# Layer 3 slots straight behind the ranks and chunks of 4, 3, 3; layer 1 statistics over two turns, fills moved

## The diff under test

Seven edits:

- The chunks of layer 3's experts become a table that all four engines use, `CHUNKS3`: 4, 3, 3 tiles for each expert, and 3, 3, 4 for the last. There are 24 chunks as before.
- At the last turn of layer 1's attention, TensorE waits for the free score banks and runs 6 fills ahead of `weighted(15)` and 2 ahead of `output_tokens(15)`. The 29 fills behind become 24.
- 9 fills in place of 4 ahead of the mixture's `turn(0)`.
- `features2(0)` comes ahead of `attended(7)`.
- VectorE, layer 1: `moments_of(middle)` comes to turn 0 behind `split(0)`, the roots and the drain to turn 1 straight behind `split(1)`.
- VectorE, layer 3: `slots(5)` comes from turn 15 (behind `output(14)`) to turn 14, straight behind `take_ranks(5)` and ahead of `projected(13)`.

```diff
+        CHUNKS3 = [(ex, i, n) for ex in range(NE3) for i, n in (
+            ((0, TPG), (TPG, 3), (ST3 - 3, 3)) if ex < NE3 - 1 else ((0, 3), (3, 3), (ST3 - TPG, TPG)))]
...
                             values(b + 1)
                             natural(b + 1, 1)
+                        if b == B - 1:
+                            pe.wait_ge(s.free, 2 * B)
+                            warm_array(6, 4)
                         weighted(b)
                         if b + 1 < B:
                             turned(b + 1)
+                    warm_array(2, 4)
                     output_tokens(B - 1)
...
                 gates(0, first=True)
-                warm_array(4, 0)
+                warm_array(9, 0)
                 turn(0, first=True)
...
                             features(g + 1)
+                        else:
+                            features2(0)
                         if g == 0:
                             layer3_keys(1)
                         attended(g)
-                        if g == NG - 1:
-                            features2(0)
                         weight_transposes(g)
...
-                chunks = [(ex, i, min(TPG, ST3 - i)) for ex in range(NE3) for i in range(0, ST3, TPG)]
+                chunks = CHUNKS3
...
             narrow_attention(1, narrow, g1)
-            warm_array(29, 0)
+            warm_array(24, 0)
...
             def from_slots():
-                q = 0
-                for ex in range(NE3):
-                    for i in range(ST3):
-                        if i % TPG == 0:
-                            q += 1
-                            pool.wait_ge(e.o_read, e3["o_read"] + q)
-                        if i % TPG == 0:
-                            pool.wait_ge(k3.numbered, LOAD_OF[q - 1] + 1)
+                for q, (ex, start, n) in enumerate(CHUNKS3):
+                    pool.wait_ge(e.o_read, e3["o_read"] + q + 1)
+                    pool.wait_ge(k3.numbered, LOAD_OF[q] + 1)
+                    for i in range(start, start + n):
                         nc.gpsimd.indirect_dma_start(
...
                         split(b)
+                        if b == 0:
+                            moments_of(middle)
+                        if b == 1:
+                            first_root(middle)
+                            for _ in range(3):
+                                better_root(middle)
+                            nc.vector.drain().then_inc(stats_ready, 1)
...
                             output(b - 1)
-                        if b == 1:
-                            moments_of(middle)
-                            first_root(middle)
-                            for _ in range(3):
-                                better_root(middle)
-                            nc.vector.drain().then_inc(stats_ready, 1)
...
                             output(b - 1)
-                        if b == B - 1:
-                            slots(NB3 - 3)
...
                             take_ranks((b - 4) // 2, bank[5][:, 384:456])
+                        if b == B - 2:
+                            slots(NB3 - 3)
                         if b:
                             projected(b - 1)
```

## The computation

```python
tau = mean - jnp.sqrt(jnp.clip(delta, 0.0))          # entmax15 over 16 logits
z = jnp.einsum('btd,dr->btr', xb, Win) * gate        # cp_mumoe, twice, with a gelu between
return jnp.einsum('btr,or->bto', z, Wout)
```

```python
C = int(math.ceil(K * S / E * CAP_FACTOR))           # 1280 rows for each expert here
cum = jnp.cumsum(onehot, axis=0) - 1                 # a token's place in its expert
keep = loc < C
buf = jnp.zeros((E, C + 1, h), x.dtype).at[e_flat, l_flat].set(xk)
a, g = jnp.split(jnp.einsum('ech,ehf->ecf', inp, W_in), 2, axis=-1)
out_e = jnp.einsum('ecf,efh->ech', jax.nn.gelu(a, approximate=False) * g, W_out)
y = (gathered * gates[..., None]).sum(axis=1)
```

## Where the time went without the edit

| | |
|---|---|
| median of 3 runs | 1208.15 us (1197.87, 1212.84, 1208.15) |
| the profiled execution | 1193.64 us, of which the span is 1191.8 |
| mean granted clock of TensorE | 0.925 |
| busy share of the span | PE 87%, DVE 63%, ACT 42%, POOL 30% |
| chain that ended last | PE 64%, DVE 18%, issue 5%, ACT 5%, DMA 4% |

### One profiled run, no edit

The page is one execution under the profiler, slowest core; times in us unless marked ns, Lnnn a source line. Parts: engine busy times, 40 slices in busy tenths (PEclk is TensorE's granted clock), DMA queues, the critical chain, the costliest instruction groups (busy, mean ns, idle before and its releaser), DMA issues.

```text
span 1191.8 us, 17698 instructions
## 1 busy us (share of the span) xinstructions
PE 1034.5 (87%) x6334; PEld 621.4 (52%) x6334; DVE 754.7 (63%) x2234; ACT 495.0 (42%) x953; POOL 359.9 (30%) x406
## 2 busy tenths in 40 slices
PE   9999999985789988999999999999999872699960
PEld 6356666663444435345766566666454441366650
DVE  2657676788776668765876666556676765434324
ACT  2655555553344442553234333332544430354524
POOL 0060000012422366103342412003326646166660
PEclk7999999985699999899999999999999985799995
DMA  7083000030000002000006333440000001501016
GB/s 188 11 289 110 1 1 1 1 79 10 1 2 2 1 1 113 1 0 1 2 3 143 72 72 73 99 102 15 1 10 29 29 28 43 192 32 34 32 39 219
DMA packets 36871, 62.01 MB, mean 52 GB/s; under 512 B 6033, under 2 KB 21112, under 8 KB 35954
## 3 DMA queue, kind: packets, MB, share of 16 engines
q1 hardware_dynamic: 32178, 52.40, 16.1%
q0 software_dynamic: 4608, 8.50, 2.2%
HBM read 40.47 MB, written 21.45 MB: 52 GB/s over the span
## 4 chain that ended last, share of the span: by engine, by line
PE 64%; DVE 18%; issue 5%; ACT 5%; DMA 4%; another core or an unknown queue 2%; POOL 1%; SPq 0%; DVEq 0%; POOLq 0%; ACTq 0%
PE bank L1164 7%; PE bank L579 6%; PE bank L482 5%; PE bank L439 5%; PE bank L1180 5%; PE bank L1226 4%; PE bank L642 3%; PE bank L410 3%; PE bank L468 2%; PE bank L475 2%; ACT att L1402 2%; PE bank L1237 2%; DVE nmax L2125 2%; DVE xw L2004 2%
## 5 line engine op out<-in xcount | busy, mean ns | idle before, releaser
L1164 PE MATMUL bank<-big_b 128*128 128x512 f32 x288 | 135.8, 596 | 0.0
L2125 DVE TENSOR_REDUCE nmax<-bank 128x16 f32<-128x1024 f32 x64 | 78.3, 1224 | 57.6 <-PE bank L585 32.5
L1726 POOL TENSOR_SCALAR xn<-xw,mean,rstd 128x128 f32<-128x128 f32 x62 | 49.4, 807 | 189.4 <-DVEq L2702 90.0
L1623 ACT ACTIVATE att<-bank 128x512 f32<-128x512 f32 (+1 forms) x72 | 42.9, 596 | 135.0 <-PE bank L1164 132.5
L1900 POOL DMA_INDIRECT expert_outs<-big_a,big_b x80 | 77.7, 972 | 69.8 <-DVE big_a L2776 47.7
L1180 PEld LDWEIGHTS bank<-big_b,att 128*128 128x128 f32 (+1 forms) x576 | 72.9, 191 | 31.6 <-issue 20.1
L2639 DVE TENSOR_TENSOR att<-att,bank 128x512 f32<-128x512 f32 (+1 forms) x72 | 49.2, 683 | 58.1 <-PE bank L1180 55.2
L1887 POOL DMA_INDIRECT expert_rows<-xw,big_b x64 | 63.2, 988 | 66.9 <-DVEq L2223 50.2
L1180 PE MATMUL bank<-big_b,att 128*128 128x128 f32 (+1 forms) x576 | 77.9, 278 | 3.3 <-DVE xw L2004 2.1
L1402 ACT ACTIVATE att<-bank 128x1024 f32<-128x1024 f32 x64 | 62.0, 1021 | 44.5 <-PE bank L621 44.5
L2004 DVE SCALAR_TENSOR_TENSOR xw<-bank,tg,xw 128x128 f32<-128x128 f32 (+2 forms) x80 | 42.9, 536 | 58.3 <-PE bank L482 43.0
(11 more groups left out here) (423 smaller groups left out, 2190.8 us busy)
## 6 DMA issues: line engine op xcount, KB each, us to landing
big_a<-gates SPq DMA_DIRECT2D x14, 1024.0 KB, 9.8
expert_rows<-big_b SPq DMA_DIRECT2D x1, 5240.0 KB, 19.6
expert_outs<-big_b SPq DMA_DIRECT2D x1, 4096.0 KB, 31.5
big_a<-expert_outs SPq DMA_DIRECT2D x6, 512.0 KB, 8.5
big_a<-expert_rows SPq DMA_DIRECT2D x1, 2620.0 KB, 15.3
big_a<-in_mask SPq DMA_DIRECT2D x2, 1024.0 KB, 11.6
big_b<-in_w_in SPq DMA_DIRECT2D x1, 2048.0 KB, 8.0
out<-xw SPq DMA_DIRECT2D x8, 256.0 KB, 2.5
```

Source lines behind the costliest of these rows:

```text
L1164: mm = nc.tensor.matmul(bank[2 * (n % 3) + k][:, :], w13[:, k, c * 128:(c + 1) * 128], xnT_all[:, g * GW:(g + 1) * GW], start=True, stop=True)
L2125: nc.vector.tensor_reduce(nmax[:, j], psum[:, 2048:3072].rearrange("p (h t) -> p h t", t=T), AX.X, MAX, negate=True).then_inc(s.free, 1)
```

## Measured

Faster: a run takes 0.59% less time than it did.

The changed kernel takes 1194.05 us in the median of 22 runs (1187.67 to 1202.62), the kernel before 1201.56 in the median of 22 (1191.29 to 1212.84). The ratio is 0.9941, with a 95% interval of 0.9916 to 0.9966: 7.1 us faster, where 18.7 were forecast and where rival 1 had 8. The profiled execution has a span of 1186.5 at a mean clock of 0.933. Lines of the changed kernel are 2 or 3 higher for VectorE than before and 2 or 6 higher for TensorE.

A forecast was written before the change was run, and what follows sets the result against it. TensorE was taken as the bound on average (64% of the chain), each edit worth the last-ending wait in its stretch. Terms -3.6 - 2.4 - 1.6 - 0.5 - 4.1 - 6.5 = -18.7 took the median from 1208.15 to 1189.5 us; range 1176 to 1207.

The forecast's parts named there:

- rival 1: Layer 3: late signals stay tied to POOL's bursts' ends, or exist only in recorded executions; -8 in all, 1200; chance 0.28.
- Statistics over two turns, -3.6: Layer 1's attention: VectorE's small operations spread over turns 0 and 1, so turn 1 falls from 10.96 to 7.28 us.
- Fills at the attention's end, -2.4: Layer 1: fills moved into idle time, the other 24 at full clock end before the tiles are ready; bounds -2.9 and +1.1.
- Rival 4: Fills in layer 1 don't hold the clock: +1.1 for -2.4, 0 for -1.6; in all -13.6, 1194.5; chance 0.07.
- Nine fills ahead of turn(0), -1.6: muMoE's start: five more fills fit in 1.53 us idle, and the clock then stays up; bounds 0 to -2.4.
- features2(0), -0.5: Similarity's last turn: 0.66 us of transposes go into 0.67 of TensorE's idle time; bounds 0 to -0.6.
- slots(5), -4.1: Layer 3's attention end: earlier slots bring the last logits, slots(7) and last eight DMAs 4.1 us sooner; bounds -2.1 and +0.85.
- The stretched burst: Layer 3's slots: VectorE locking GpSimd out of a shared port would stretch POOL's burst, +0.2 for one blocked operation.
- Chunks, -6.5: Layer 3's experts: 4, 3, 3 shortens seven periods by 0.7 each and the last expert by 1.5; bounds -11 and +5.
- rows 7: Profile rows of an expert's 15.8 us period; said not to decide whether lateness stays 2.8 or release follows burst's end.
- The bound of 14.4: Experts: a period can fall to TensorE's busy time of 14.4 us, giving -11 with the last burst's.
- Rival 3: Experts: POOL stops at the third chunk, so the kernel is slower, +15 or 1223; chance 0.06.

The follow-up runs named there:

- e4: The kernel before with one edit alone, layer 1's statistics over turns 0 and 1: 1186.81 us, ratio 0.9929.
- e12: e8 with the fills at the attention's end as in the change (6, 2 and 24): 1188.17 us, ratio 0.9943.
- e8: The changed kernel with all fills and features2(0) as before, so statistics, slots and chunks alone: 1181.86 us, ratio 0.9888.
- e13: e8 with 24 fills for 29 behind the attention and none ahead: 1188.87 us, ratio 0.9952.
- e10: e8 with nine fills in place of four ahead of turn(0): 1183.01 us, ratio 0.9914.
- e3: The changed kernel with all fills as before (none ahead, 29 behind, 4 ahead of turn(0)): 1182.21 us, ratio 0.9888.
- e7: The changed kernel with the fills as before and slots(5) back behind output(14): 1186.13 us, ratio 0.9931.
- e9: The changed kernel with the fills as before and chunks of 4, 4, 2: 1183.08 us, ratio 0.9896.
- e1: The changed kernel with chunks of 4, 4, 2 again, all else kept: 1189.98 us, ratio 0.9945.
- e5: The changed kernel with experts 0 to 6 written by SP's plain DMAs to an unread buffer, not POOL's bursts (output incomplete): 1173.35 us, ratio 0.9839.
- e6: e5 with chunks of 4, 4, 2 (output lacks seven experts): 1179.01 us, ratio 0.9873.
- e11: e12 with 29 fills in place of 24 behind the attention: 1181.60 us, ratio 0.9906.

## Looking back

### Why the prediction came out as it did

The time, the sign and "within 2%" were right, the range held it. The sum was not: 18.7 for 7.1. Three of its six terms were wrong in size and one in sign, and in part they cancelled. That the time came nearer (1189.5 forecast, 1194.05 measured) is luck: the three runs from which it was counted had a median of 1208.15, and 22 runs have 1201.56, from which the sum gives 1182.9. In the order of the prediction:

- **Statistics over two turns, -3.6.** The stage gave 3.66 in the profile (10.96 to 7.29), as forecast. But the edit alone is worth 8 (e4), so the term was under half of what the edit brings. The sentence "Behind the stall TensorE's own matmuls set the pace again" was the step that stopped short: the term had no place for what the clock does later. In the profile before there were three more low stretches behind the stall, 17 us in all at half speed; in e4's there is one of 3.4 in that part, in five other profiles with the statistics moved 10.2.
- **Fills at the attention's end, -2.4.** The forecast named the transposes near 452.5 less 3.6, and they came so, 2.2 sooner. The failed step is that it looked no further than they: it said that the 24 fills end before the tiles are ready, counted the wait of 1.6 as free, and let muMoE behind it run at full clock. Measured: +6 (e12 against e8), with the number of fills alone +7 (e13 against e8). Its upper bound, +1.1, came from fills that don't hold the clock; they held it, and it fell behind the gap that follows them. Rival 4 had the wrong place too.
- **Nine fills ahead of turn(0), -1.6.** Nothing measurable (e10). In the changed kernel's profile the stretch is as forecast, but the low clock of 478.3 that the fills were meant to remove is also gone in the profiles with four fills once the statistics had moved, all but e3's (the first matmuls of turn(0) at 475.21 take 2.08 there): two terms of the sum were priced on the same low clock.
- **features2(0), -0.5.** 0.6 in the profile (L1077 to L1149 took 5.31, now L1083 to L1155 takes 4.72), nothing in the runs (e8), within its bounds.
- **slots(5), -4.1.** Right in size: 4.3 (e7), and in most of its steps. y(14) and the weighted sums came later, the second burst started 17.0 behind the ranks (15.5 forecast), and the last logits were taken 5 sooner (4.1 forecast), since in POOL's gap they weren't late at all. The last eight DMAs did not follow them by as much: they come straight behind the second burst, 2.9 sooner in the profile. The stretched burst that the prediction weighed at +0.2 is no more than that: the DMAs stay 1.28 apart but for two, which take 1.16 and 1.08 for 0.97 (1002.81 and 1004.28), 0.3 in all; whether a blocked port is the reason, no run tests.
- **Chunks, -6.5.** 1 at most (1 by e9 and e3, 0.5 by e1 and the changed kernel), about the -1 of rival 1. The step that failed is "if the lateness stays at 2.8, the period falls by 1.0": the down projection did end 0.9 earlier in the period of the changed kernel, and the lateness grew by as much or more (4.6). The mean period stays at 15.9 with either cut (e9 and e3). What rows 7 were said not to decide, the release tied to the burst's end, is nearer to what happened: in bursts without a stop the copy came 1.8 to 2.3 behind the last DMA's end in before, e3, e8 and e9, and up to 3.0 in e1 and the changed kernel. It isn't a strict rule: with a stop of 1.1 to 1.3 inside the burst it came 1.05 to 1.3 behind the end, and in e7 ahead of it. The bound of 14.4 for a period without lateness was sound: 14.15 in e5 and e6, but it takes the bursts away and not other chunks.
- **The rivals.** Rival 1 has its number, 1200 for a median of 1208 and thus 8, but by other parts: it had the statistics at -3.6, the fills at -2.4 and the slots, which gained, at +0.9. Its half on the signals tied to the bursts holds in the main. Its other half, recorded executions alone, could not be tested: what the Trainium skill, "NOTIFIC — the notification-queue block", section "Overflow: three behaviours, one of which stalls the engine", says of a producer held back is neither shown nor refuted by these runs. Rival 3's stop at the third chunk shows (1.25 at 1126.83) but costs nothing in the whole.

With the parts as measured by ratios: -8.5 for statistics, -5 for slots, -1 for chunks, +6.5 for fills, 0 for features2, in all -8, against -7.1 measured. The interval of each ratio is 2 to 3 us to either side, so the agreement says little about any one part.

### What to carry to other kernels

Count fills against the data that they wait for, not against their own price: 24 that ended 1.6 us early cost 6 to 7 us, 29 that ended 0.5 early cost nothing that can be measured, and since the clock's state ahead of them differed from run to run, a few too many were cheaper here than a few too few. Price a stall with the low clock that follows it, also some hundred microseconds later, and when two edits are priced on low-clock stretches of one profile, test each alone. Where a long burst of POOL's indirect DMAs runs beside an engine's chain, the chain's late starts can be the bound: moving work inside the burst gained at most 1 us here, a gap in the burst let the logits through at once, and taking the bursts away gained 9 to 12.

### What the runs showed of the hardware

- Late starts. Beside bursts of POOL's indirect DMAs (0.97 each, every 1.28) VectorE, idle, took TensorE's logits 4.2 us after the matmuls' end (998.85 and 1003.01 before), and a copy 2.8 after (1117.57 and 1120.32); gelus on ACT were late by 2 us as well. With the same bytes written by plain DMAs of SP the copy came 0.03 behind, and a period fell from 15.9 to 14.15.
- The clock. Stretches at 1.2 GHz began 5.7 us behind the fills' end and a gap of 1.60 (445.45 and 451.13 in the changed kernel), or 3.6 behind it (447.34 and 450.92 in e13), and lasted 10.2, 20.5 and 20.5 us (the changed kernel, e12, e13), though TensorE was busy for 87 to 88% of them. The same kernel can run at more or less low clock: e1's runs lie near 0.925 or near 0.936 of mean clock, 8 us apart. It goes with the scatter of 15 us in the changed kernel's runs: the six above 1198 lie at 0.921 to 0.927, the seven below 1191 at 0.930 to 0.935. Kernels with 29 fills scatter too, by 1.6 (e9) to 8.9 (e11).
